# Preparing all query tiles but the first inside the attention loop, and splitting the first keys on ScalarE and VectorE

## What was changed

One query tile is prepared ahead of the loop, in place of eight. The first keys are loaded in two halves, cast on ScalarE and subtracted on VectorE, and stored and loaded by SyncE's queue. The other seven tiles are cut into 28 tasks of 128 columns: VectorE forms the terms of a task (`terms`) behind the second score pass of an odd step, TensorE turns them in the next even step (`turn_queries`, into the bank of `opsum`), and ScalarE evicts them (`take_queries`). Four tasks lie in the first eight steps, 24 in the first 12 rounds of the loop (two in a round of six steps). The statistics of all tiles are still made in the preparation, by the kernel's own `layer_norm`.

```diff
+QUARTERS = 4
+TASKS = PAIRS * QUARTERS
+FIRST_TASKS = 2 * QUARTERS
+QUERY_STAGES = 4
+TASK_LOOPS = (TASKS - FIRST_TASKS) // 2
...
-        q_stackT = sb("q_stackT", [STACK, BATCH, HEADS, SEQ], BF16)
+        q_stackT = sb("q_stackT", [STACK, TASKS, 2, 2 * REP, SEQ], BF16)
+        q_mean, q_rstd = sb("q_mean", [P, TASKS]), sb("q_rstd", [P, TASKS])
...
+                load_tiles(0)
+                for half in range(2):
+                    sp.dma_start(kfull[:, k_halves[half]], ctx_k[0][:, k_halves[half]]).then_inc(first_in[half], 16)
                 for half in range(2):
                     sp.dma_start(maskrow[half * SEQ:(half + 1) * SEQ, :], mask).then_inc(mask_in, 16)
-
+                load_tiles(1)
+                for q in range(2):
+                    store_first(q)
+                store_first(2)
+                load_tiles(2)
                 for j in range(2):
                     load_v(sp, j, j, True)
-                sp.wait_ge(k_stored, 48)
+                for nq in (1, 2, 3):
+                    load_rows(0, nq)
                 sp.wait_ge(ev_act, 2)
                 sp.wait_ge(ev_dve, 2)
-                for j in range(SLOTS):
+                load_queries(sp, 0, 0, 0)
+                for j in range(1, SLOTS):
...
-                load_ctx(pool, 0)
...
-                for part in range(K_PARTS):
-                    split(pool, carrier, 0, part)
-                    if part in (0, 3, 5):
-                        store_part(pool, 0, part // 2)
+                pool.wait_ge(first_rest, 4)
                 load_ctx(pool, 1)
-                for t in range(LATE_THIRD, PAIRS):
-                    pool.wait_ge(q2_ready, t + 1)
-                    nc.gpsimd.tensor_tensor(q_stack[:, t % 2, :, 5, :], third_of(t), q_stack[:, t % 2, :, 3, :],
-                                            ALU.subtract).then_inc(q3_pool, 1)
-                pool.wait_ge(k_in, carrier)
...
-                for t in range(PAIRS):
-                    if t % 2 == 0:
-                        dve.wait_ge(x_in[t // 2], 16)
-                    last = v.bn_stats(bn[:, t, :], X[:, t, :])
-                link(last)
...
-                    link(v.tensor_scalar(qn, X[:, t, :], mv[:, t, 0:1], rstd[:, t:t + 1], ALU.subtract, ALU.mult))
-                    if t >= 2:
-                        dve.wait_ge(tr_ready, 4 * (t - 1))
-                    v.tensor_copy(q_stack[:, s, :, 0, :], qs).then_inc(q1_ready, 1)
-                    dve.wait_ge(q1_ready, t + 1)
-                    if t >= LATE_THIRD + 2:
-                        dve.wait_ge(q3_pool, t - LATE_THIRD - 1)
-                    link(v.tensor_tensor(rs, qs, q_stack[:, s, :, 0, :], ALU.subtract))
-                    v.tensor_copy(q_stack[:, s, :, 3, :], rs).then_inc(q2_ready, 1)
-                    if t < LATE_THIRD:
-                        dve.wait_ge(q2_ready, t + 1)
-                        v.tensor_tensor(q_stack[:, s, :, 5, :], rs, q_stack[:, s, :, 3, :],
-                                        ALU.subtract).then_inc(q3_ready, 1)
-                    if t >= 1:
-                        evac(t - 1)
-                evac(PAIRS - 1)
...
+                def norm(lo, hi, turn):
+
+                    layer_norm(nc, dve, link, X, (lo, hi), bn, mv, var, std, rstd, newt, var_ready, std_ready, turn)
+                    link(v.tensor_scalar(rstd[:, lo:hi], rstd[:, lo:hi], float(HD) ** -0.5, None, ALU.mult))
+
+                def subtract(q, half):
+
+                    dve.wait_ge(first_cast, 2 * q + half + 1)
+                    dst = kfull if q == 0 else kpart[2]
+                    cols = k_halves[half]
+                    v.tensor_tensor(dst[:, cols], kfull[:, cols], kpart[q][:, cols],
+                                    ALU.subtract).then_inc(first_rest, 1)
+
+                def evac(q):
+                    dve.wait_ge(tr_ready, q + 1)
+                    v.tensor_copy(q_stackT[:, q].rearrange("p b h s -> p h b s"),
+                                  qtp[q][:].rearrange("p h (b s) -> p h b s", b=2)).then_inc(ev_dve, 1)
...
+                dve.wait_ge(x_in[0], 16)
+                norm(0, 1, 1)
+                subtract(0, 0)
+                link(v.tensor_scalar(xq[:], X[:, 0, :], mv[:, 0, 0:1], rstd[:, 0:1], ALU.subtract, ALU.mult))
+                v.tensor_copy(q_stack[:, :, 0, :], qs).then_inc(q1_ready, 1)
+                subtract(0, 1)
+                dve.wait_ge(first_rest, 2)
+                subtract(1, 0)
+                dve.wait_ge(q1_ready, 1)
+                link(v.tensor_tensor(rs, qs, q_stack[:, :, 0, :], ALU.subtract))
+                v.tensor_copy(q_stack[:, :, 3, :], rs).then_inc(q2_ready, 1)
+                subtract(1, 1)
+                dve.wait_ge(q2_ready, 1)
+                v.tensor_tensor(q_stack[:, :, 5, :], rs, q_stack[:, :, 3, :], ALU.subtract).then_inc(q3_ready, 1)
+                for group in (1, 2):
+                    dve.wait_ge(x_in[group], 16)
+                    if group == 1:
+                        for q in (1, 3):
+                            evac(q)
+                norm(1, PAIRS, 2)
+                for dst, src in ((q_mean, mv[:, :, 0:1]), (q_rstd, rstd[:].rearrange("p (t o) -> p t o", o=1))):
+                    link(v.tensor_copy(dst[:].rearrange("p (t q) -> p t q", q=QUARTERS),
+                                       src.to_broadcast([P, PAIRS, QUARTERS])))
...
+                def cast(q, half):
+
+                    if q == 0:
+                        act.wait_ge(first_in[half], 16)
+                    else:
+                        act.wait_ge(first_rest, half + 1)
+                    nc.scalar.copy(kpart[q][:, k_halves[half]], kfull[:, k_halves[half]]).then_inc(first_cast, 1)
...
+                nc.scalar.activation(std[:, 0:1], var[:, 0:1], ACT.Sqrt).then_inc(std_ready, 1)
+                for q in range(2):
+                    for half in range(2):
+                        cast(q, half)
+                act.wait_ge(q1_ready, 1)
+                for term in (1, 2):
+                    nc.scalar.copy(q_stack[:, :, term, :], q_stack[:, :, 0, :]).then_inc(copy_act, 1)
+                act.wait_ge(q2_ready, 1)
+                nc.scalar.copy(q_stack[:, :, 4, :], q_stack[:, :, 3, :]).then_inc(copy_act, 1)
+                for q in (0, 2):
+                    evac(q)
+                act.wait_ge(var_ready, 2)
+                nc.scalar.activation(std[:, 1:], var[:, 1:], ACT.Sqrt).then_inc(std_ready, 1)
...
+        q_ps = opsum[0:STACK, :].bitcast(BF16).rearrange("p (h n) -> p h n", n=P)
...
+        TASK_AT = {FIRST_STEPS + 2: FIRST_TASKS, FIRST_STEPS + 4: FIRST_TASKS + 1}
...
+            def turn_queries(n, pair):
+
+                pe.wait_ge(q_ready, n - QUARTERS + 1)
+                if pair is None:
+                    pe.wait_ge(cleared, 1)
+                else:
+                    pe.wait_ge(outT_ready, pair + 1)
+                for h in range(2 * REP):
+                    last = nc.tensor.transpose(q_ps[:, h, :], q_terms[:, h].rearrange("p a d -> p (a d)"), identb[:])
+                last.then_inc(q_turned, 1)
+
+            def step(i, k, loads, pair, first=0, last=NI, task=None):
...
+                if task is not None:
+                    turn_queries(task, pair if known(k - 3) else None)
                 if k % 2 == 0 and known(k - 1):
                     turn(i - 1, k - 1, range(TAIL, CHUNKS))
+                if task is not None:
+                    pe.wait_ge(q_evac, task - QUARTERS + 1)
...
-            pe.wait_ge(cleared, 1)
             for i in range(FIRST_STEPS):
-                step(i, i, 64 * (i // SLOTS) + 64, (i - 3) // 2)
-            with pe.Fori(0, (NI - FIRST_STEPS) // STEP_UNITS) as m:
-                for k in range(FIRST_STEPS, FIRST_STEPS + STEP_UNITS):
-                    step(STEP_UNITS * m + k, k, 64 * (STEP_UNITS // SLOTS) * m + 64 * (k // SLOTS) + 64,
-                         STEP_UNITS // 2 * m + (k - 3) // 2)
+                step(i, i, 64 * (i // SLOTS) + 64, (i - 3) // 2, task=None if i % 2 else QUARTERS + i // 2)
+            for loops in (range(TASK_LOOPS), range(TASK_LOOPS, (NI - FIRST_STEPS) // STEP_UNITS)):
+                with pe.Fori(loops.start, loops.stop) as m:
+                    for k in range(FIRST_STEPS, FIRST_STEPS + STEP_UNITS):
+                        task = TASK_AT.get(k) if loops.start == 0 else None
+                        step(STEP_UNITS * m + k, k, 64 * (STEP_UNITS // SLOTS) * m + 64 * (k // SLOTS) + 64,
+                             STEP_UNITS // 2 * m + (k - 3) // 2, task=None if task is None else 2 * m + task)
...
+            def terms(n):
+
+                at = QUERY_STAGES * (n - QUARTERS)
+                norm = q_norm[:].rearrange("p (h d) -> p h d", d=HD)
+                rest = q_rest[:].rearrange("p (h d) -> p h d", d=HD)
+
+                def three(x, count):
+                    return x.rearrange("p h (o d) -> p h o d", o=1).to_broadcast([P, 2 * REP, count, HD])
+
```

(223 more changed lines are left out.)

## The program it belongs to

```python
# x: (16, 64, 512); ctx: (16, 1601, 128); mask: (64, 1601); 32 query heads, 8 key/value heads of 16
def cross(q, k, v, mask):
    xq = q.reshape(b, s, 8, 4, 16)
    xk, xv = k.reshape(b, t, 8, 16), v.reshape(b, t, 8, 16)
    scores = einsum('bsgrd,btgd->bgrst', xq, xk) / sqrt(16) + mask
    return einsum('bgrst,btgd->bsgrd', softmax(scores), xv)

x = x + cross(layernorm(x), ctx, ctx, mask)
x = x + latent_attention(layernorm(x))      # not touched
x = x + ffn_fp8(layernorm(x))               # not touched
```

## The kernel as it stood

| what | before |
|---|---|
| median of three runs | 1911.43 us (1910.68 to 1912.64) |
| the profiled execution | 1911.09 us, span 1909.5 us |
| granted TensorE clock, mean | 0.988 |
| TensorE (PE) busy, whole span | 1813.8 us (95%) |
| 0 to 53 us: PE, VectorE (DVE), ScalarE (ACT), GpSimd (POOL) busy | 18.58, 40.73, 30.14, 20.73 us |
| 293 to 413 us, in the loop: PE, DVE, ACT, POOL busy of 120 us | 117.32, 74.20, 77.99, 86.69 us |

### Profiler output for the unedited kernel

One profiled execution on the slowest core, in us unless ns is written; L12 is line 12 of the kernel. 1 busy time (PEld: TensorE's weight loads), 2 busy tenths in 40 slices (PEclk: granted clock), 3 DMA queues, 4 the chain that ended last, 5 costly groups with the idle time before them and its releaser, 6 DMA issues. The chain is left out here.

```text
span 1909.5 us, 46556 instructions
## 1 busy us (share of the span) xinstructions
PE 1813.8 (95%) x16704; PEld 1155.4 (61%) x16704; DVE 1271.3 (67%) x2122; ACT 849.0 (44%) x1824; POOL 676.2 (35%) x702
## 2 busy tenths in 40 slices
PE   3799999999999999996999999999999999899998
PEld 3577767766766776774365555556565555454553
DVE  8566666666566666664377777777777775479874
ACT  5466666666666666664323233232323233241111
POOL 4677777777777777752000000000000000000000
PEclk9899999999999999998999999999999999999999
DMA  4233434443444444331412121211111110010000
GB/s 149 84 112 116 117 118 118 119 124 116 118 120 120 123 120 122 103 84 40 149 45 68 60 59 55 68 60 51 47 49 51 49 40 21 13 65 6 12 11 17
DMA packets 118316, 148.78 MB, mean 78 GB/s; under 512 B 48064, under 2 KB 80448, under 8 KB 118272
## 3 DMA queue, kind: packets, MB, share of 16 engines
q1 hardware_dynamic: 112128, 115.45, 21.0%
q0 software_dynamic: 6144, 32.79, 4.9%
HBM read 106.50 MB, written 35.40 MB: 74 GB/s over the span
## 5 line engine op out<-in xcount | busy, mean ns | idle before, releaser
L1446 DVE CUSTOM_DVE_ANT_0 shift<-scores,maskrow 128x1601 f32<-128x1601 f32 x256 | 467.7, 1827 | 316.5 <-PE scores L1345 316.5
L1490 ACT ACTIVATE probsT<-tring 128x512 f32<-128x512 f32 (+1 forms) x896 | 444.3, 571 | 152.6 <-PE tring L1366 135.8
L1258 POOL TENSOR_SCALAR shift<-shift,negmax 128x1601 f32<-128x1601 f32 x256 | 410.5, 1607 | 202.2 <-DVE negmax L1446 198.2
L508 PE MATMUL rope_ps<-xT,wslot 128*128 128x512 f32 x1024 | 467.7, 600 | 4.7 <-DMA wslot<-in_wq_rope 4.7
L1366 PE MATMUL tring<-ident,shift 128*128 128x128 f32 x3072 | 393.2, 278 | 10.9 <-POOL shift L1258 8.3
L1366 PEld LDWEIGHTS tring<-ident,shift 128*128 128x128 f32 x3072 | 334.6, 141 | 49.4 <-ACT probsT L1490 14.2
L508 PEld LDWEIGHTS rope_ps<-xT,wslot 128*128 128x128 f32 x1024 | 185.0, 190 | 204.0 <-issue 203.9
L489 POOL COPY vpair<-vnat 64x32 f32 (+1 forms) x256 | 53.0, 207 | 670.2 <-PE out_ps L544 616.9
L1345 PE MATMUL scores<-kslot,qslot 96*128 96x512 bf16 (+1 forms) x1024 | 218.7, 336 | 13.4 <-DVE negmax L1446 7.6
L688 ACT ACTIVATE aprobs<-aprobs 128x512 f32<-128x512 f32 x128 | 80.6, 630 | 258.4 <-DVE aprobs L618 258.4
L1380 PE MATMUL opsum<-probsT,vslot 128*17 128x256 f32 x3072 | 185.6, 380 | 0.6 <-issue 0.6
(11 more groups left out here) (152 smaller groups left out, 1947.6 us busy)
## 6 DMA issues: line engine op xcount, KB each, us to landing
kparts_scratch<-kpart POOLq DMA_DIRECT2D x48, 400.2 KB, 4.9
kslot<-kparts_scratch SPq DMA_DIRECT2D x128, 150.1 KB
wslot<-in_wq_rope SPq DMA_DIRECT2D x64, 256.0 KB, 2.6
vslot<-in_ctx_v SPq DMA_DIRECT2D x128, 110.5 KB, 2.2
kfull<-in_ctx_kT POOLq DMA_DIRECT2D x16, 800.5 KB, 8.3
kslot<-kparts_scratch SPq DMA_DIRECT2D x128, 100.1 KB
wdeq_scratch<-wdone SPq DMA_DIRECT2D x28, 256.0 KB, 2.0
wslots<-wdeq_scratch SPq DMA_DIRECT2D x28, 256.0 KB, 3.0
```

The source lines that it names most:

```text
L508: last = nc.tensor.matmul(rope_ps[half][:], wslot[s][:, ch, :], xT[:, ch, half * 512:(half + 1) * 512], start=(ch == 0), stop=(ch == DC - 1))
L1258: g.tensor_scalar(shift[j][:, 0:CTX_LEN], shift[j][:, 0:CTX_LEN], -1.0, negmax[:, j:j + 1], ALU.mult, ALU.add).then_inc(moved, 1)
L1446: v.tensor_tensor_reduce(out=shift[j][:, 0:CTX_LEN], in0=sc_flat[:, 0:CTX_LEN], in1=maskrow[:], scale=-1.0, scalar=3.0e38, op0=ALU.add, op ...
L1490: a.activation(dst, src, ACT.Exp).then_inc(exped, 1)
```

## Measured

The kernel now needs 4.5% more time.

The changed kernel takes 1997.84 us (median of four runs, 1995.33 to 1999.45), against 1911.06 us before (median of four runs beside it): ratio 1.0452, 95% interval 1.0434 to 1.047. It is 86.8 us slower.

A forecast was written before the change was run, and what follows sets the result against it. Two stages were taken to count, the preparation and the attention loop with TensorE 97.8% busy: 1911 - 24 (preparation) + 21 (turns and evictions) + 60 (VectorE's delay paid by TensorE) = 1968 us, range 1908 to 1994.

The forecast's parts named there:

- The gain ahead of the loop: Preparation: with seven of eight query tiles and GpSimd's first-key split removed, first score pass at 29 us, about 24 us gained.
- The turns and evictions on TensorE and ScalarE: Loop, 28 tasks: eight transposes on TensorE and one eviction on ScalarE, 0.75 us a task less slack, 21 us in all.
- The 0.5 us for the eviction in ScalarE's order: Loop, ScalarE: a 0.96 us eviction between two exponentials holds the last chunk of the turn back by about 0.5 us.
- VectorE's delay in the gap: After odd steps' second score pass: small operations wait for GpSimd, about 1.0 us in 13 tasks, 4.4 in 14, 75 us.
- What TensorE pays of it: Loop: of the 75 us that VectorE's small operations are delayed behind GpSimd, TensorE pays some 60 us.

## Afterwards

### Why the prediction of 1968 us (1908 to 1994) was too low

The direction was right, and so was the main mechanism, that VectorE's small operations wait for GpSimd and hold TensorE up. The size was not: 57 us were forecast, 86.8 measured, and 1997.84 us lies just above the range. The sum had no term for TensorE's lower clock behind its waits, which cost 35 us.

**The main cause.** The kernel is 86.8 us slower because VectorE's casts and products, new in the loop, do not get through while GpSimd runs a move or a subtraction, and the score pass that TensorE waits for stands behind them. TensorE then stands, and behind the longer waits it works at a lower clock. With these operations left out the kernel took 1905.4 us. With all of them there, but GpSimd's subtractions cut to a few columns, it took 1933.5 us, and with its moves cut as well 1901.9 us. GpSimd's shorter work speeds the loop by itself too, where no such operation lies, but only by 1%. GpSimd's work in their way is thus what costs, not their own length, 1.6 us, which fits the idle gap of 1.9. The Trainium skill says it in "SBUF — State Buffer" (section "SBUF: two separate sides"): of GpSimd and a VectorE operation that needs the ports they share, the one that starts first keeps them for its whole instruction and the other is blocked. The trace agrees for a cast that started 0.11 us behind a move of 1.60 us: it took 1.71 us, and 0.38 with the moves cut short.

**The gain ahead of the loop (24 us forecast): right.** The first score pass starts 24.15 us earlier, and some 22 us earlier in the other runs with the same preparation.

**The turns and evictions on TensorE and ScalarE (21 us forecast): too high.** Without VectorE's operations the loop is 13.6 us longer than before, 0.49 us for each of 28 tasks. That is no more than the eight transposes at the old pace. The 0.5 us for the eviction in ScalarE's order, which I had put beside it, was not lost on balance: TensorE waited 10.1 us for ScalarE, where the waits of the loop before show none, but 5.7 us less for GpSimd and VectorE, and stood only 2.7 us longer in all.

**VectorE's delay in the gap (75 us forecast): right in sum, in part by luck.** 14 tasks behind a move and two subtractions took some 5.84 us, 10 behind a move alone 3.06, and 3 behind a move and the addition of the earlier output 4.03. Less the gap of 1.9 us that is 14 x 3.94 + 10 x 1.16 + 3 x 2.13 = 73 us. I had thought that the small operations would wait for both subtractions at once and all run behind them; they get in one by one, one between two instructions of GpSimd, with about the same sum. The addition of the earlier output I had overlooked.

**What TensorE pays of it (60 us forecast): the step that failed.** I counted only the time that TensorE stands, and put the pace at which it works behind a wait at no change. The standing came out as forecast, though the fifth that I took off for slack was a guess. TensorE's waits for VectorE's score pass were 71.6 us, against 5.5 without VectorE's operations, those for ScalarE 4.5 against 10.1, and all in all it stood 60.2 us longer. What the sum did not hold is the lower clock. In the 6.3 us behind a wait of 3.7 us the granted clock was 0.58, so TensorE ran mostly at 1.2 GHz in place of 2.4, and four score matmuls took 1.52 us in place of 0.84. From the loop's first score pass to the last task's turn the same 5449 matmuls kept TensorE busy for 534.5 us at a mean granted clock of 0.94, and without VectorE's operations for 499.5 us at 0.99: 35.0 us more. The clocks give about the same, as 6% of 612.4 us less 1% of 517.2 is 32 us (an estimate from rounded clocks). With TensorE kept busy by idle transposes through most of these waits the clock was 0.98 and the same matmuls took some 507 us, so about 27 of the 35 us came back. As TensorE's standing and idle transposes together grew by 16 us, partly in the jumps of the longer loop body, the time fell by 11.4 us only. All in all VectorE's operations cost 95.2 us of the loop, not 60: 60.2 of standing and 35.0 of slower work.

**The sum as it was**: 24.1 us gained ahead of the loop, 13.6 lost for the turns, 60.2 for TensorE's standing, 35.0 for its lower clock: 84.7 us between the two profiles, 86.8 between the medians.

**What stays open.** The small product in the preparation before, 3.83 us, seems to have waited for two subtractions of GpSimd in a row, while in the loop an operation of VectorE always got in between; why was not tried. By the profile's times it even started 0.44 us before the first of them (16.86 and 17.30 us), so for this row the trace does not agree with the rule quoted above, by which the first keeps the ports. Why TensorE waited less for ScalarE when VectorE held it up, 4.5 us in place of 10.1, was not tried either.

### What to carry to other kernels

Idle time of VectorE is not free for casts and two-input products while GpSimd is busy: price each such operation by the GpSimd instruction that can run in the same place, not by its own length. Where an engine that sets the pace waits for some microseconds, look at its granted clock behind the wait too, and count that with the wait. In a loop that is full on its slowest engine the discount for slack is small: of some 73 us of delay TensorE stood for 60.

### What was not expected of the hardware

- The score passes of VectorE, which read PSUM and SBUF, took 1.827 us in all kernels, with or without GpSimd at work; reciprocals of 0.18 us within a running move and reductions of 0.44 us within a running cast of GpSimd were not held up either. The casts and products were, and in five tasks to a small part the first scaling (0.47 to 0.53 us, for 0.34 in the others and with the moves cut short).
- Behind one wait of 3.7 us TensorE's granted clock was 0.58 over the next 6.3 us, and behind each of the 13 waits of 3.6 us or more it was 0.50 to 0.76 over as long; behind the ten waits of 0.8 to 0.9 us, in tasks with only a move in the way, it stayed at 1.00 and the four score matmuls at 0.85 us.
- With a loop body of four unrolled rounds of six steps TensorE stood for 3.09 and 2.63 us where the body starts over, without a wait that the profile shows; with a body of one round it did not.
